# Layer 2 attention: the row maximum of the scores taken as a running minimum of the scaled, negated scores

## The edit

`find` no longer takes the maximum of a piece with a reduction. It multiplies the piece by minus the query's scale, writes the product as bf16 to a scratch tile that nothing reads, and accumulates the minimum of the products; pieces 1 and 2 start from the minimum of the piece before, which is read as a second scalar operand, so every `find` waits for the one before it. The third piece's result is the minimum of the row. `largest` is gone, and `move` only adds ln 255.

```diff
--- before.py
+++ after.py
@@ -1799,7 +1799,7 @@
 
 L2_LAG = 2
 L2_TENSOR_ORDER = (("score", 1, 2), ("score", 2, 0), ("score", 2, 1), ("mix", -L2_LAG))
-L2_VECTOR_ORDER = (("find", 1, 2), ("largest", 1), ("move", 1), ("find", 2, 0), ("find", 2, 1), ("finish", -L2_LAG))
+L2_VECTOR_ORDER = (("find", 1, 2), ("move", 1), ("find", 2, 0), ("find", 2, 1), ("finish", -L2_LAG))
 L2_GROUP = 4
 F16_STEP = 2.0 ** -24
 L2_BANKS, L2_BANK, L2_PIECES = 7, 512, 3
@@ -1935,16 +1935,16 @@
             pieces = score_pieces(UNITS)
             LN255 = float(np.log(255.0))
             r, rT = st.sb("r", [P, TURNS_OUT, T_KEYS], I16), st.sb("rT", [P, TURNS_OUT, NT_KEYS, P], I16)
-            top, larger, shift = st.sb("top", [P, DEPTH, L2_PIECES]), st.sb("larger", [P, DEPTH]), st.sb("shift", [P, DEPTH])
+            least, shift = st.sb("least", [P, DEPTH, L2_PIECES]), st.sb("shift", [P, DEPTH])
+            scaled = st.sb("scaled", [P, 2 * L2_BANK], BF16)
             sums, total = st.sb("sums", [P, DEPTH, NT, L2_GROUP, L2_PIECES]), st.sb("total", [P, NT, L2_GROUP])
             ps_s, ps_o = st.ps("ps_s", [P, L2_BANKS * L2_BANK]), st.ps("ps_o", [P, NT, L2_GROUP * HD])
-            names = ("s_made", "topped", "shift_made", "exp_made", "o_made", "summed", "out_made")
-            s_made, topped, shift_made, exp_made, o_made, summed, out_made = (st.sem(s) for s in names)
+            names = ("s_made", "found", "shift_made", "exp_made", "o_made", "summed", "out_made")
+            s_made, found, shift_made, exp_made, o_made, summed, out_made = (st.sem(s) for s in names)
             turned = [[st.sem(f"turned{p}{j}") for j in range(2)] for p in range(TURNS_OUT)]
             half = lambda j: slice(j * WIDE, (j + 1) * WIDE)
             bank_of = lambda bank, width: ps_s[:, bank * L2_BANK:bank * L2_BANK + width]
             read_by = lambda m, j: L2_PIECES * (m + 1) if j else L2_PIECES * m + (1 if pieces[L2_PIECES * m][1] == WIDE else 2)
-            larger_found = st.sem("larger_found")
             with st.block() as block:
                 @block.sync
                 def _(sp):
@@ -2011,26 +2011,23 @@
                     def find(m, k):
                         _, width, bank, _ = pieces[L2_PIECES * m + k]
                         dve.wait_ge(s_made, L2_PIECES * m + k + 1)
-                        if m >= DEPTH and k == 0:
-
-                            dve.wait_ge(larger_found, m - DEPTH + 1)
-                        nc.vector.tensor_reduce(top[:, m % DEPTH, k:k + 1], bank_of(bank, width), AX.X, ALU.max).then_inc(topped, 1)
-
-                    def largest(m):
-                        p = slice(m % DEPTH, m % DEPTH + 1)
-                        dve.wait_ge(topped, L2_PIECES * (m + 1))
-                        if m >= DEPTH:
-
+                        h, n = divmod(m, NT)
+                        so_far = None
+                        if m + k > 0:
+                            dve.wait_ge(found, L2_PIECES * m + k)
+                        if k > 0:
+                            so_far = least[:, m % DEPTH, k - 1:k]
+                        elif m >= DEPTH:
                             dve.wait_ge(shift_made, m - DEPTH + 1)
-                        nc.vector.tensor_reduce(larger[:, p], top[:, m % DEPTH, :], AX.X, ALU.max).then_inc(larger_found, 1)
+                        nc.vector.tensor_scalar(scaled[:, 0:width], bank_of(bank, width), minus_q_scale[:, n, h:h + 1], so_far, ALU.mult, ALU.min,
+                                                accum_out=least[:, m % DEPTH, k:k + 1]).then_inc(found, 1)
 
                     def move(m):
-                        h, n = divmod(m, NT)
                         p = slice(m % DEPTH, m % DEPTH + 1)
                         if m >= DEPTH:
                             dve.wait_ge(exp_made, L2_PIECES * (m - DEPTH + 1))
-                        dve.wait_ge(larger_found, m + 1)
-                        nc.vector.tensor_scalar(shift[:, p], larger[:, p], minus_q_scale[:, n, h:h + 1], LN255, ALU.mult, ALU.add).then_inc(shift_made, 1)
+                        dve.wait_ge(found, L2_PIECES * (m + 1))
+                        nc.vector.tensor_scalar(shift[:, p], least[:, m % DEPTH, L2_PIECES - 1:L2_PIECES], LN255, None, ALU.add).then_inc(shift_made, 1)
 
                     def finish(m):
 
@@ -2050,7 +2047,7 @@
                         nc.vector.tensor_tensor(by_head(out[:, :, cols]), by_head(ps_o[:]),
                                                 total[:].unsqueeze(3).to_broadcast([P, NT, L2_GROUP, HD]), ALU.mult).then_inc(out_made, 1)
 
-                    in_turn({"find": find, "largest": largest, "move": move, "finish": finish}, L2_VECTOR_ORDER, UNITS)
+                    in_turn({"find": find, "move": move, "finish": finish}, L2_VECTOR_ORDER, UNITS)
 
 
         with Stage(nc, "l2x_out") as st:
```

## The program it belongs to

```python
q, k = (x @ Wq + bq).reshape(1, B * N, H, hd), ...
q = _fq_sym(q * scale, axis=-1)      # integers of -127 to 127 times a scale for each token and head
k = _fq_sym(k, axis=-1)
v = _fq_sym(v, axis=2)
attn = jnp.einsum('bhqd,bhkd->bhqk', q, k)
attn = jax.nn.softmax(attn.astype(jnp.float32), axis=-1)
attn = _fq_unsigned(attn, axis=-1)   # round to 255 steps of the row's largest probability
out = jnp.einsum('bhqk,bhkd->bhqd', attn, v)
```

## Where the time went without the edit

| | us |
|---|---|
| time, median of 3 runs (713.17 to 714.85) | 713.47 |
| span of the profiled execution's slowest core | 710.8 |
| TensorE busy in that span | 548.0 |
| VectorE busy | 474.8 |
| ScalarE busy | 377.2 |
| exponentials of the changed stage (L2002), busy | 87.2 |
| maxima of its pieces (L2017), busy | 79.7 |
| score multiplications of its pieces (L1969), busy | 67.5 |

### One profiled run, no edit

How to read it: one execution, slowest core, us unless ns; L and a number is a source line. 1 busy time by engine, 2 the same in 40 slices (tenths; PEclk the granted TensorE clock), 3 DMA queues, 4 the chain that set the end, 5 groups by cost and what they waited for, 6 DMA issues and landing times. The chain is left out here.

```text
span 710.8 us, 9707 instructions; the slowest of 8 cores (694.5 to 710.8 us)
## 1 busy us (share of the span) xinstructions
PE 548.0 (77%) x3192; PEld 387.2 (54%) x3192; DVE 474.8 (67%) x1176; ACT 377.2 (53%) x838; POOL 42.4 (6%) x70
## 2 busy tenths in 40 slices
PE   1799999976698988999886558877788755386643
PEld 1688889863387776888665247631222222255521
DVE  4577777762288997998664831358888855646456
ACT  6587777751364388635561322258888862313211
POOL 1121221201000000000002000100000000000000
PEclk9999999988899999999999657985555556769976
DMA  8402222205944436433403008108989992000000
GB/s 260 141 1 90 90 90 97 83 0 155 292 141 107 145 92 195 144 90 107 137 11 90 0 2 255 46 0 142 178 156 159 167 149 68 0 0 1 1 1 15
DMA packets 103074, 69.23 MB, mean 97 GB/s; under 512 B 72976, under 2 KB 98672, under 8 KB 101872
## 3 DMA queue, kind: packets, MB, share of 16 engines
q1 hardware_dynamic: 103024, 68.62, 37.8%
HBM read 51.57 MB, written 0.26 MB: 73 GB/s over the span
## 5 line engine op out<-in xcount | busy, mean ns | idle before, releaser
L2002 ACT ACTIVATE l2x_r<-l2x_ps_s,l2x_shift,l2x_q_scale 128x512 int16<-128x512 f32 (+1 forms) x96 | 87.2, 915 | 15.8 <-DVE l2x_shift L2033 14.6
L2017 DVE TENSOR_REDUCE l2x_top<-l2x_ps_s 128x1 f32<-128x512 f32 (+1 forms) x96 | 79.7, 863 | 14.1 <-PE l2x_ps_s L1969 13.6
L1969 PE MATMUL l2x_ps_s<-KT,l2x_QT 64*128 64x512 bf16 x128 | 67.5, 606 | 23.3 <-ACT l2x_r L2002 21.1
L1127 PE MATMUL l0f_ps_y<-l0f_down,l0f_hid 128*128 128x256 f32 (+1 forms) x188 | 51.7, 398 | 10.4 <-DVE l0f_hid L1160 10.0
L317 PE MATMUL l0x_ps<-l0x_w_buf,l0x_xs 128*128 128x256 f32 (+1 forms) x256 | 51.0, 343 | 8.0 <-ACT l0x_xs L446 6.5
L1115 PE MATMUL l0f_ps_g<-HT,l0f_up 128*128 128x256 f32 (+1 forms) x188 | 50.3, 391 | 6.5 <-PEq L998 6.5
L1115 PE MATMUL l0f_ps_u<-HT,l0f_up 128*128 128x256 f32 (+1 forms) x188 | 49.8, 389 | 0.0
L317 PEld LDWEIGHTS l0x_ps<-l0x_w_buf,l0x_xs 128*128 128x128 f32 x256 | 41.4, 200 | 13.9 <-issue 5.7
L1157 DVE TENSOR_TENSOR l0f_half<-l0f_half,l0f_ps_u 128x256 f32<-128x256 f32 (+1 forms) x47 | 19.7, 420 | 35.6 <-ACT l0f_half L1145 17.0
L1115 PEld LDWEIGHTS l0f_ps_g<-HT,l0f_up 128*128 128x128 f32 (+1 forms) x188 | 36.8, 197 | 12.2 <-issue 6.9
L1127 PEld LDWEIGHTS l0f_ps_y<-l0f_down,l0f_hid 128*128 128x128 f32 (+1 forms) x188 | 33.0, 193 | 18.7 <-DVE l0f_hid L1160 13.3
(11 more groups left out here) (465 smaller groups left out, 1131.6 us busy)
## 6 DMA issues: line engine op xcount, KB each, us to landing
l0f_up<-in_l0f_up SPq DMA_DIRECT2D x23, 512.0 KB, 4.9
l0x_w_buf<-in_l_w SPq DMA_DIRECT2D x8, 1024.0 KB, 6.6
l0f_down<-in_l0f_down SPq DMA_DIRECT2D x23, 256.0 KB, 6.5
l0x_p_buf<-in_l_p SPq DMA_DIRECT2D x8, 512.0 KB, 8.1
l3x_wo<-in_l3x_o SPq DMA_DIRECT2D x1, 2048.0 KB, 12.9
CT<-in_ctxT SPq DMA_DIRECT2D x1, 1792.0 KB, 19.8
l1f_up<-in_l1f_upT SPq DMA_DIRECT2D x1, 1024.0 KB, 11.2
l1f_up<-in_l1f_gateT SPq DMA_DIRECT2D x1, 1024.0 KB, 13.5
```

The costliest lines, as they stand in the source:

```text
L1127: ins = nc.tensor.matmul(ps_y[:, n, :], hid[0:r, s, n * P:(n + 1) * P], down[0:r, i % RING, j, :], start=(b == 0 and n == 0), stop=(b == N ...
L1969: ins = nc.tensor.matmul(bank_of(bank, width)[:, c:c + L2_BANK], QT[rows, h // PAIR, n * P:(n + 1) * P], KT[rows, h // PAIR, first + c:fir ...
L2002: nc.scalar.activation(r[:, m % TURNS_OUT, first:first + width], bank_of(bank, width), ACT.Exp, scale=q_scale[:, n, h:h + 1], bias=shift[: ...
L2017: nc.vector.tensor_reduce(top[:, m % DEPTH, k:k + 1], bank_of(bank, width), AX.X, ALU.max).then_inc(topped, 1)
```

## Forecast, written ahead of the run

VectorE's work was taken to be on the path in the ring with ScalarE. Short units: 0.15 + 0.2 + 0.3 - 0.3 = +0.35 us, long about +0.15 us; over 32 units some 8 us, hence 721 us, between 715 and 731.

## Measured

Change in run time: +1.1%.

The changed kernel takes 722.03 us (median of 4 runs) against 713.32 us (4 runs) before, measured together. The ratio is 1.0113, interval 1.0062 to 1.0163: slower by about 8 us. One run of 764.64 us had a whole die at a lower clock: it is among the four of the median, and without it the median is 719.68 us, but it is not in the ratio.

A forecast was written before the change was run, and what follows sets the result against it.

The forecast's parts named there:

- VectorE is on the path: In the stage of about 103 us, ScalarE and VectorE hold each other in a ring; VectorE's work counts in both unit kinds.
- The waits between the pieces: In each unit, every piece waits for the one before, starting 0.03 us after its end: some 0.2 us a unit.
- The read-out of the accumulator: After each piece on VectorE, bringing out the accumulated value was estimated at 0.1 us a piece, 0.3 us a unit.
- The scalar operands: In each piece's multiply, a scalar operand or two adds 0.04 to 0.08 us; 0.15 us in the short unit's sum.
- What was removed: Before each shift, the small maximum goes: 0.16 us and about 0.11 us until the shift, 0.27 us a unit.
- The shorter shift: In each unit's shift on VectorE, losing the scalar operand saves perhaps 0.04 us.
- The two kinds of unit: In the stage, short units (2.89 us) gain 0.35 us; long ones (3.50 us, 0.49 us waiting for scores) about 0.15 us.
- The way to the other side: In the pieces, multiply streams faster than maximum, VectorE leaves the path: about 702 us; given little, chance of faster 0.07.

## Looking back

### Why the prediction was right, and which of its terms were not

The forecast was 721 us, between 715 and 731, and slower; the change measured 722.03 us against 713.32 us, a ratio of 1.0113. The direction and the size came out. The sum behind them had the right engine and the wrong main term, and its errors offset each other, which was luck.

A unit is one of the stage's 32 blocks of rows. Its scores come in three pieces; VectorE finds the row's extreme over them and makes of it the shift, the bias for which ScalarE's exponentials wait.

**The main cause.** Each piece's multiply waits for the read-out of the piece before it, the instruction that brings out the accumulated minimum. With the waits and the starting value (the minimum so far, read as a second scalar operand) taken out of the changed kernel, and the small reduction over the three pieces' results put back, it took 713.99 us against 713.71 us. The stretch, from the first to the last exponential's start in the stage, fell from 111.3 to 104.7 us (102.9 us before the change). With only the waits put back into that kernel the stretch was 113.6 us.

Where VectorE's time in a unit went, in us from one shift to the next where the view shows no wait for scores:

| kernel | shift to first piece | the three pieces, until what follows starts | small reduction to shift | sum | stretch |
|---|---|---|---|---|---|
| before | 0.13 | 2.49 | 0.27 | 2.89 | 102.9 |
| before, pieces chained | 0.13 | 2.85 | 0.26 | 3.24 | 106.5 |
| changed, unchained, one scalar operand | 0.16 | 2.68 | 0.26 | 3.10 | 104.7 |
| the same with a second operand | 0.16 | 2.79 | 0.26 | 3.21 | 106.9 |
| the same unchained kernel with the waits | 0.15 | 3.10 | 0.27 | 3.52 | 113.6 |
| changed, no accumulator | 0.13 | 3.23 | none | 3.36 | 108.5 |
| changed | 0.16 | 3.28 | none | 3.44 | 111.3 |

The first row is a unit of the common kind and holds some 0.05 us of a wait for scores that is too short for the view to mark. Elsewhere in the same kernel the three maxima took 2.41 us instead of 2.46 us, and the unit 487.28 - 484.44 = 2.84 us (timeline of VectorE: start, us, instruction):

```profile
477.94 0.16 DVE L2025 TENSOR_REDUCE l2x_larger<-l2x_top 128x1 f32<-128x3 f32 x1
478.13 0.21 DVE L2033 TENSOR_SCALAR l2x_shift<-l2x_larger,l2x_minus_q_scale 128x1 f32<-128x1 f32 x1
...
484.44 0.21 DVE L2033 TENSOR_SCALAR l2x_shift<-l2x_larger,l2x_minus_q_scale 128x1 f32<-128x1 f32 x1
484.57 2.41 DVE L2017 TENSOR_REDUCE l2x_top<-l2x_ps_s 128x1 f32<-128x1024 f32 x3
487.01 0.16 DVE L2025 TENSOR_REDUCE l2x_larger<-l2x_top 128x1 f32<-128x3 f32 x1
487.28 0.21 DVE L2033 TENSOR_SCALAR l2x_shift<-l2x_larger,l2x_minus_q_scale 128x1 f32<-128x1 f32 x1
```

**VectorE is on the path: right.** The exponential waits for the shift, the shift for VectorE. Before the change ScalarE waited 14.6 us for it in 18 of 32 units, now 24.7 us in all of them. With an unrelated VectorE product of 0.6 us added to each unit of the kernel before, which nothing waits for, the stretch grew by 8.7 us, as it did with the change.

**The waits between the pieces: named, but sized at half.** The step said that a chained operation starts 0.03 us after the end of the last, some 0.2 us a unit. Here the next multiply starts 0.12 to 0.13 us after its predecessor's read-out has ended, where without the wait it starts along with that read-out of 0.08 us: 0.21 us for each of two waits, 0.42 us a unit. With maxima in place of multiplies the gap is 0.10 us, and the two waits cost 0.35 us a unit against the first row of the table, 0.40 us against the 2.84 us. The 0.03 us came from instructions in another stage, which waited for one semaphore and read SBUF; why the gap is longer here was not tested. The stretch grew by only 3.6 us from these waits in the kernel before and by 8.9 us in the unchained one: before, every second unit had a wait for scores, of 0.49 us, to take them up.

The Trainium skill's page "VectorE: DVE Perf Modes", section "The DRAIN you can't avoid", says that the next operation does not start before the pipe is empty, that one which nothing holds starts earlier, and that a semaphore after each one costs nothing extra, from a measurement on copies. On the earlier start the trace agrees: unchained maxima overlap by 0.07 us. On the semaphore this case measures otherwise: in the kernel before, putting the wait between the maxima makes the three of them 2.81 us instead of 2.46 us. The measurement decides.

**The read-out of the accumulator: not the cost it was taken for.** The step priced it at 0.1 us a piece, 0.3 us a unit, by analogy with ScalarE. The instruction exists and takes 83 ns. Unchained, the next multiply starts in the same hundredth of a microsecond as the read-out, and nothing is lost. Taken out of the chained kernel, accumulator and read-out together are worth 0.08 us a unit, and most of that is already in the 0.42 us, since those waits were measured with the read-out in place. So for waits and read-out together the forecast had 0.5 us, and the runs show 0.42 to 0.45 us: the one was sized too low by about 0.2 us, the other too high by as much, and the two nearly cancel.

**The scalar operands: right in kind, sized at half.** The step had 0.04 to 0.08 us a piece, 0.15 us a unit. The multiply with one operand takes 0.75 us for 512 columns where the maximum took 0.69 us, and with two 0.81 us: 0.06 us each, five operands in a unit, 0.30 us. For the second operand this was tested by itself (0.11 us a unit, 2.2 us of the stretch). For the first it is argued: maximum and multiply differ in more than the operand, but the shift, at one column, is also recorded 0.06 us shorter without its operand (0.15 instead of 0.21 us).

**What was removed: 0.3 us forecast, 0.2 us measured.** The unchained kernel with the waits (3.52 us) and 0.11 us for the second operand would be 3.63 us with the small reduction; the changed kernel, without it, needs 3.44 us, so it is worth 0.19 us and not its 0.27 us. The starts show the reason: the small reduction began 0.04 us after the last read-out had ended, the shift that takes its place begins 0.11 us after it. The shorter shift, forecast at 0.04 us, gains nothing: the next piece starts 0.16 us after the shift's start, where it was 0.13 us.

Along the table the steps are +0.21 us for multiplies in place of maxima, +0.11 us for the second operand, +0.42 us for the waits, -0.19 us for the small reduction: together the 3.44 - 2.89 = 0.55 us that the two traces show. As the last step was worked out from the total, the sum proves nothing by itself; 0.27 us less the 0.07 us of the later start gives 0.20 us for it by another way. The forecast began from 3.26 us a unit, where 103 us over 32 units are 3.22 us; no term of its sum used it.

**The two kinds of unit: short by +0.35, long by +0.15 us forecast.** Measured are 2.89 to 3.44 us, +0.55 us, and 3.50 to 3.44 us, -0.06 us. In the long unit VectorE had waited 0.49 us for scores. The trace after shows no such wait, so it took up the added work there. Over a pair that is +0.49 us, where the forecast had +0.50 us: a short unit that was sized too low and a long one that was sized too high gave the right sum. Only one part of the forecast needed no cancellation: that VectorE's work counts.

**The way to the other side, rightly held unlikely.** The multiply was to stream 512 columns in 0.43 us where the maximum took 0.69 us; VectorE would then have left the path and the time been about 702 us. From PSUM, 512 float32 columns take 0.75 us, with the accumulator and without it, and 0.43 us was seen in SBUF only. Each further column costs the multiply 1.04 ns (0.751 and 1.284 us for 512 and 1,024 columns), as it costs the maximum. The same page of the Trainium skill, section "Why PSUM operands drop a tier", says that float32 from PSUM is kept to the slowest mode (1x); this trace agrees, in so far as the multiply is no faster there than the maximum.

### What to carry to other kernels

Folding a small final reduction into a running one saves one short instruction and makes every large one wait for its predecessor's result: here 0.2 us saved against 0.42 us of waits and 0.11 us of a second operand in each unit. Where pieces can be reduced independently, keep them so and combine at the end. Even so the multiply gained nothing over the maximum here: unchained, it took 713.99 us against 713.71 us. In a ring of two engines, where each waits for what the other frees, look at a pair of units together: an added cost is first taken up by the wait of the unit that has one, and counts in full once that wait is gone.

### What the runs showed of the hardware that was not expected

- A multiply with an accumulated output on VectorE is two instructions, the second of 83 ns; the next multiply starts along with it, 0.68 us after the start of a 512-column one that is recorded with 0.75 us. If it waits for the result, it starts after 0.88 to 0.89 us.
- Accumulating costs the stream nothing: 751 ns and 1,344 ns with it and without it.
- Instructions that wait for a predecessor on their own engine did not all start equally soon: 0.03 us after its end where a small reduction follows a maximum (2.49 us until it, of which 2.46 us are the maxima), 0.10 us where the next maximum of a piece follows, 0.12 to 0.13 us behind a read-out. In the kernel before, the shift followed its small reduction by 0.03 us in the first unit (477.94 + 0.16 to 478.13) and by 0.11 us in a later one (487.01 + 0.16 to 487.28). From the third unit on the code has a second wait there, for exponentials long done, ahead of the wait for the reduction. The gaps of 0.10 us and more all come with such a second wait ahead; the small reduction, at 0.03 us behind a maximum and 0.04 us behind a read-out, has its second wait behind the one for the pieces. Whether that makes the difference was not tested.
